# A recommendation tower's last unit: gram and pairs handled tile by tile, with transposes on TensorE meanwhile

**Trace summary.** How to read it: one execution, slowest core, us unless ns; L and a number is a source line. 1 busy time by engine, 2 the same in 40 slices (tenths; PEclk the granted TensorE clock), 3 DMA queues, 4 the chain that set the end, 5 groups by cost and what they waited for, 6 DMA issues and landing times.

```text
span 384.0 us, 14390 instructions
## 1 busy us (share of the span) xinstructions
PE 332.1 (86%) x6272; PEld 317.8 (83%) x6272; DVE 188.4 (49%) x702; ACT 213.7 (56%) x303; POOL 254.6 (66%) x264
## 2 busy tenths in 40 slices
PE   0768769669889999999899979999999999999747
PEld 0768658659879998998799969999899989998747
DVE  0869642676417851587128721576248822850111
ACT  3477542766337842785258813785378626873212
POOL 5877777777777777777777777777777777600000
PEclk9996996898999999999999989999999999999958
DMA  7996742853225532553345522553354424400220
GB/s 191 248 237 176 199 159 67 267 173 105 85 72 204 158 106 71 194 149 97 80 151 149 160 80 72 199 152 103 86 189 124 127 59 171 125 0 5 103 75 1
DMA packets 33123, 49.64 MB, mean 129 GB/s; under 512 B 18275, under 2 KB 19939, under 8 KB 33061
## 3 DMA queue, kind: packets, MB, share of 16 engines
q1 hardware_dynamic: 23977, 31.75, 26.8%
q0 software_dynamic: 8192, 16.79, 16.4%
q10 hardware_dynamic: 891, 0.18, 0.2%
HBM read 38.21 MB, written 10.49 MB: 127 GB/s over the span
## 4 chain that ended last, share of the span: by engine, by line
PE 49%; POOL 33%; issue 12%; DMA 3%; ACTq 1%; ACT 1%; DVE 0%; SPq 0%
POOL emb L305 33%; PE op L586 21%; PE wp L595 12%; PE gp L615 8%; PE tp L604 4%; DMA emb<-in_tbl,idx 1%; DMA scratch<-gram 1%; PE wp L690 1%; ACTq L174 1%; DMA idx<-in_ids 1%; PE op L628 0%; PE op L629 0%; PE op L630 0%; PE tp L628 0%; PE tp L630 0%
## 5 line engine op out<-in xcount | busy, mean ns | idle before, releaser
L305 POOL DMA_INDIRECT emb<-in_tbl,idx x256 | 253.8, 992 | 79.5 <-issue 76.8
L586 PE MATMUL op<-hot,tab_hi 125*128 125x256 f32 x640 | 170.7, 302 | 27.2 <-DVE hot L342 25.0
L342 DVE TENSOR_SCALAR hot<-idx_hot 125x256 fp32r<-125x256 f32 x640 | 148.8, 303 | 74.5 <-PE op L586 64.7
L586 PE MATMUL op<-hot,tab_lo 125*128 125x256 f32 x640 | 163.9, 292 | 0.9 <-issue 0.9
L586 PEld LDWEIGHTS op<-hot,tab_hi 125*128 125x128 f32 x640 | 127.7, 200 | 30.3 <-DVE hot L342 15.1
L586 PEld LDWEIGHTS op<-hot,tab_lo 125*128 125x128 f32 x640 | 128.0, 200 | 1.1 <-issue 1.1
L422 ACT ACTIVATE embT<-tp 128x512 f32<-128x512 f32 x64 | 83.6, 1310 | 0.5 <-PE tp L604 0.5
L422 ACT ACTIVATE embT<-op 128x256 f32<-128x256 f32 x80 | 55.5, 694 | 30.0 <-PE op L586 28.9
L615 PE MATMUL gp<-embT 128*32 128x27 f32 x4096 | 54.4, 197 | 13.0 <-issue 8.7
L615 PEld LDWEIGHTS gp<-embT 128*32 128x32 f32 x4096 | 45.9, 111 | 22.1 <-issue 17.7
L422 ACT ACTIVATE gram<-gp 128x432 f32<-128x432 f32 x32 | 30.2, 944 | 58.3 <-PE gp L615 58.3
(11 more groups left out here) (87 smaller groups left out, 253.1 us busy)
## 6 DMA issues: line engine op xcount, KB each, us to landing
idx_hot<-in_ids_hot SPq DMA_DIRECT2D x40, 256.0 KB
scratch<-gram SPq DMA_DIRECT2D x8, 864.0 KB
emb<-in_tbl,idx POOLq DMA_INDIRECT x256
scratch<-gram SPq DMA_DIRECT2D x8, 416.0 KB
spare<-scratch SPq DMA_DIRECT2D x83, 27.0 KB
emb<-in_tbl SPq DMA_DIRECT2D x4, 448.0 KB
gram<-in_tbl SPq DMA_DIRECT2D x3, 448.0 KB
spare<-in_tbl SPq DMA_DIRECT2D x3, 448.0 KB
```

What stands on the lines that cost most here:

```text
L305: nc.gpsimd.indirect_dma_start(emb[t][:, f, :], None, tables[f], bass.IndirectOffsetOnAxis(ap=idx[:, u * TILES + t, f:f + 1], axis=0),).th ...
L342: last = nc.vector.tensor_scalar(hot[n % 2][:, c, :], ids_of, float(c), None, ALU.is_equal)
L586: last = nc.tensor.matmul(op[n % 2][:, 0:N], part_of[:, k, c, :], hot[n % 2][:, c, :], start=(c == 0 and part_of is tab_hi), stop=(c == VC ...
```

**Old kernel.**

- time, median of 3 runs: 389.03 us (387.62 to 390.66)
- the profiled execution's own time, its span: 385.76 us, 384.0 us
- mean granted TensorE clock: 0.955
- PE busy, ACT busy, DVE busy in the span: 332.1, 213.7, 188.4 us
- last unit: the second gram part of tile 0 is in `gram`: 351.66 us
- last unit: the fourth gram part is in `gram`: 361.61 us
- last unit: ScalarE begins to round chunk 0, 1, 2: 369.51, 370.54, 371.27 us
- end of the last result copy: 382.05 us

**Computes.**

```python
# e: one row of each of 26 tables per sample, (2048, 26, 128)
combined = jnp.concatenate([dense_output[:, None, :], e], axis=1)        # 27 vectors of 128
interactions = jnp.einsum('bfd,bgd->bfg', combined, combined)           # gram, 27 x 27 per sample
z = jnp.concatenate([dense_output, interactions[:, iu, ju]], axis=1)    # 351 pairs above the diagonal
h = jnp.concatenate([z, dense_output], axis=1)                          # 607 wide
h = jnp.maximum(h @ W_top1 + b_top1, 0.0)                               # to 512
h = jnp.maximum(h @ W_top2 + b_top2, 0.0)                               # to 256
y = h @ W_top3                                                          # to 1
```

**Patch.** For the last unit alone, `gram` is laid out tile by tile. The gram of tile 0 is written as soon as its two parts are there, and its pairs are read by SyncE; the same follows for tile 1, whose reads are shared by SyncE and ScalarE. Tile 0's pairs are cut into high and low parts in one instruction each, tile 1's by chunk. Behind `last_dense` TensorE gets 54 transposes of the identity into banks whose contents nobody reads before they are overwritten.

```diff
--- before.py
+++ after.py
@@ -142,6 +142,7 @@
         gp_free = [sem(f"gp_free{b}") for b in range(2)]
         s_scratch = sem("s_scratch")
         s_pairs = [sem(f"s_pairs{c}") for c in range(ZC)]
+        s_pairs_tile_1 = [sem(f"s_pairs_tile_1_{c}") for c in range(ZC)]
         pairs_hi_done = sem("pairs_hi_done")
         pairs_cut = sem("pairs_cut")
         dense_hi_done = sem("dense_hi_done")
@@ -175,12 +176,24 @@
                           bass.AP(scratch.tensor, (f * FX + f + step) * R, [[(FX + 1) * R, n], [32 * FX * R, J], [1, R]])
                           ).then_inc(s_pairs[c], 16)
 
+        def read_last(eng, read, t, semaphore):
+
+            step, f, n, c, at = read
+            eng.dma_start(pairs[at:at + n, c, :].rearrange("p (j t q) -> p j t q", j=J, t=TILES)[:, :, t, :],
+                          bass.AP(scratch.tensor, f * FX * R + t * FX * Q + (f + step) * Q,
+                                  [[FX * R + Q, n], [32 * FX * R, J], [1, Q]])).then_inc(semaphore, 16)
+
+        def last_gram(t):
+
+            return flat(gram[:, :, :])[:, t * F * Q:(t + 1) * F * Q].rearrange("p (f q) -> p f q", q=Q)
+
         T_AFTER = {0: (0, 0), 1: (0, 1), 2: (0, 2), 3: (0, 3), 4: (1, 0), 5: (1, 1), 6: (1, 2), 7: (1, 3)}
         T_FIRST = {1: (0, 0), 2: (0, 1), 4: (0, 2), 5: (0, 3), 7: (1, 0), 9: (1, 1)}
         T_LATE = [(1, 2), (1, 3)]
         FLOAT_AFTER = {1: 2, 3: 3, 5: 4}
         PIECE_AFTER = {0: 2, 1: 3, 2: 4, 3: 5}
         PAIRS_AFTER = 7
+        WARM = 54
         assert NC == 5
 
         block = ctx.enter_context(nc.Block())
@@ -237,8 +250,31 @@
             def read_pairs(u):
                 wait(sp, pairs_cut, u)
                 sp.wait_ge(s_scratch, (u + 1) * 32)
-                for read in READS if u + 1 < U else READS[0::2]:
+                for read in READS:
                     read_step(sp, read)
+
+            def write_last(t):
+                for b in range(2):
+                    sp.wait_ge(gp_free[b], (U - 1) * TILES + t + 1)
+                if t == 0:
+                    for c in range(ZC):
+                        sp.wait_ge(s_pairs[c], (U - 1) * READS_OF[c] * 16)
+                src = last_gram(t).rearrange("p f q -> p (f q)")
+                at = t * FX * Q
+                sp.dma_start(bass.AP(scratch.tensor, at, [[FX * R, P], [1, F * Q]]), src).then_inc(s_scratch, 16)
+                sp.dma_start(bass.AP(scratch.tensor, at + F * Q, [[FX * R, P], [1, STEP * Q]]),
+                             src[:, 0:STEP * Q]).then_inc(s_scratch, 16)
+
+            def last_unit():
+                write_last(0)
+                sp.wait_ge(pairs_cut, U - 1)
+                sp.wait_ge(s_scratch, U * 32)
+                for read in READS:
+                    read_last(sp, read, 0, s_pairs[read[3]])
+                write_last(1)
+                sp.wait_ge(s_scratch, (U + 1) * 32)
+                for read in READS[0::2]:
+                    read_last(sp, read, 1, s_pairs_tile_1[read[3]])
 
             sp.dma_start(flat(idx[:, :, :]), ids).then_inc(s_idx, 16)
             load_chunk(0, 0)
@@ -269,8 +305,10 @@
 
             for u in range(U):
                 load_chunk(u + 2, 0)
-                if u + 1 < U:
-                    load_dense(u + 1)
+                if u + 1 == U:
+                    last_unit()
+                    break
+                load_dense(u + 1)
                 write_gram(u)
                 if u == 0:
                     load_piece(3)
@@ -324,6 +362,10 @@
         last_2 = gp
         last_3 = wp
 
+        def of_tile(a, chunks, t):
+
+            return a[0:ZP + 1, chunks, :].rearrange("p c (j t q) -> p (c j) t q", j=J, t=TILES)[:, :, t, :]
+
         def chunk_rows(c):
             return slice(0, ZP + (c == ZC - 1))
 
@@ -370,11 +412,16 @@
                 dve.wait_ge(dense_hi_done, u + 1)
                 nc.vector.tensor_tensor(dense_lo[:, :], src, dense_hi[:, :].bitcast(fp32), ALU.subtract).then_inc(dense_cut, 1)
 
-            def cut_chunk(c):
-                dve.wait_ge(pairs_hi_done, U + c)
-                rows = chunk_rows(c)
-                nc.vector.tensor_tensor(pairs_lo[rows, c, :], pairs[rows, c, :], pairs_hi[rows, c, :].bitcast(fp32),
-                                        ALU.subtract).then_inc(pairs_cut, 1)
+            def cut_tile_0():
+                dve.wait_ge(pairs_hi_done, U)
+                nc.vector.tensor_tensor(of_tile(pairs_lo, slice(0, ZC), 0), of_tile(pairs, slice(0, ZC), 0),
+                                        of_tile(pairs_hi, slice(0, ZC), 0).bitcast(fp32), ALU.subtract)
+
+            def cut_tile_1(c):
+                dve.wait_ge(pairs_hi_done, U + c + 1)
+                nc.vector.tensor_tensor(of_tile(pairs_lo, slice(c, c + 1), 1), of_tile(pairs, slice(c, c + 1), 1),
+                                        of_tile(pairs_hi, slice(c, c + 1), 1).bitcast(fp32), ALU.subtract
+                                        ).then_inc(pairs_cut, 1)
 
             def cut_last_h(m):
                 dve.wait_ge(h_hi_done, 2 * (U - 1) + m + 1)
@@ -401,8 +448,9 @@
                     cut_h(u - 1, 1)
                 cut_dense(u)
                 if u + 1 == U:
+                    cut_tile_0()
                     for c in range(ZC):
-                        cut_chunk(c)
+                        cut_tile_1(c)
                     for m in range(M1):
                         cut_last_h(m)
                     break
@@ -464,7 +512,8 @@
                     act.wait_ge(s_scratch, u * 32)
                 act.wait_ge(gp_full[b], u * TILES + t + 1)
                 at = t * Q + b * QB
-                copy(gram[:, :, at:at + QB].rearrange("p f r -> p r f"),
+                to = gram[:, :, at:at + QB] if u + 1 < U else last_gram(t)[:, :, b * QB:(b + 1) * QB]
+                copy(to.rearrange("p f r -> p r f"),
                      gp[b][:, 0:QB * F].rearrange("p (q f) -> p q f", f=F)).then_inc(gp_free[b], 1)
 
             def cut_pairs(u):
@@ -473,10 +522,14 @@
                 wait(act, l1_full, 2 * u)
                 copy(flat(pairs_hi[:, :, :]), flat(pairs[0:ZP + 1, :, :])).then_inc(pairs_hi_done, 1)
 
-            def cut_chunk(c):
-                act.wait_ge(s_pairs[c], U * READS_OF[c] * 16)
-                rows = chunk_rows(c)
-                copy(pairs_hi[rows, c, :], pairs[rows, c, :]).then_inc(pairs_hi_done, 1)
+            def cut_tile_0():
+                for c in range(ZC):
+                    act.wait_ge(s_pairs[c], U * READS_OF[c] * 16)
+                copy(of_tile(pairs_hi, slice(0, ZC), 0), of_tile(pairs, slice(0, ZC), 0)).then_inc(pairs_hi_done, 1)
+
+            def cut_tile_1(c):
+                act.wait_ge(s_pairs_tile_1[c], READS_OF[c] * 16)
+                copy(of_tile(pairs_hi, slice(c, c + 1), 1), of_tile(pairs, slice(c, c + 1), 1)).then_inc(pairs_hi_done, 1)
 
             def last_tower():
                 for m in range(M1):
@@ -530,12 +583,12 @@
                     hidden_2(u - 1)
                     gram_out(u, 1, 1)
                     result(u - 1)
-                    act.wait_ge(pairs_cut, u)
-                    act.wait_ge(s_scratch, (u + 1) * 32)
+                    cut_tile_0()
+                    act.wait_ge(s_scratch, (U + 1) * 32)
                     for read in READS[1::2]:
-                        read_step(act, read)
+                        read_last(act, read, 1, s_pairs_tile_1[read[3]])
                     for c in range(ZC):
-                        cut_chunk(c)
+                        cut_tile_1(c)
                     break
                 gram_out(u, 0, 0)
                 if u:
@@ -634,6 +687,13 @@
                 for m in range(M1):
                     cols = slice(m * P, (m + 1) * P)
                     three(last_1[m][:, 0:N], wd_hi[:, cols], wd_lo[:, cols], dense_hi[:, :], dense_lo[:, :], True, False)
+
+            def keep_busy():
+
+                for b in range(2):
+                    pe.wait_ge(gp_free[b], U * TILES)
+                for i in range(WARM):
+                    nc.tensor.transpose(gp[i % 2][:, 0:P], ident[:, :], ident[:, :])
 
             def last_tower():
                 for c in range(ZC):
@@ -708,6 +768,7 @@
                     grams(u, 1, 1)
                     layer_3(u - 1)
                     last_dense()
+                    keep_busy()
                     break
                 grams(u, 0, 0)
                 if u:
```

**Predicted.** The last unit's end was taken to be set by a gram write-and-read round trip before TensorE's 36 products. A shorter write and full clock, less the transposes' delay, gave 4.6 us, tempered for stalls: 384.7 us, range 383.2 to 387.4.

**After the run.** New time over old: 0.9892, so faster.

| | before | changed kernel |
|---|---|---|
| median of 5 runs | 389.03 us (386.29 to 391.86) | 383.02 us (382.87 to 385.22) |
| ratio, 95% interval | | 0.9892 (0.9853 to 0.9932) |
| profiled execution, its span | 385.76 us, 384.0 us | 385.22 us, 383.4 us |
| mean granted TensorE clock | 0.955 | 0.968 |

A forecast was written before the change was run, and what follows sets the result against it.

The forecast's parts named there:

- TensorE's clock in the last first layer: Last unit: the clock should stay full through the 36 first-layer products, at 0.114 us each, ending at 373.1.
- The write: Last unit's gram write, bound by its bytes: half written behind 361.6, so 1.6 us off, landing at about 364.7.
- nothing won there, as assumed: Last unit's reads behind the gram write: they keep their number and their runs, so nothing is taken off.
- The transposes' own price: The 54 transposes occupy TensorE from 363.0 to about 368.95, delaying the first-layer products by some 0.3 us.
- the gain without the full clock: Last unit: if TensorE's clock isn't full, only about 1.8 us would be won.
- the early write and reads of tile 0 cost nothing: Last unit: tile 0's write and 15 issues end near 360.5, before the last gram part at 361.6, so cost nothing.
- The sum of 4.6 us: Layer 2 of the last unit begins about 4.6 us earlier than at 377.71, with nothing behind it changed.
- the few tenths that I took off it for stalls: Deduction from the 4.6 us for stalls in TensorE's issue and in the DMA queues.
- The way to slower that I had named: Transposes don't hold the clock: products start 1.0 us later at half clock, 390.1 us; chance 0.05 of slower by over 1%.

**Why the prediction was right, and the term it left out.**

I had forecast 384.7 us, 4.3 us below 389.03. The changed kernel took 383.02 us as a median, 6.0 us less and just under the 383.2 at which my range began; the ratio, 0.9892 (0.9853 to 0.9932), gives a gain of 4.2 us, or 384.8 us against the 389.03. The forecast was right in the mechanism: the write became shorter and the clock stayed up. That it fits to 0.1 us is partly luck: the interval is 3 us wide, the two profiles give 3.55 us for the last unit, and one cost was missing from the sum.

**The main cause is TensorE's clock in the last first layer.** Before the change TensorE stood idle for 7.3 us between the dense products and the first pairs, the granted clock went from 1.00 to 0.50 (2.4 to 1.2 GHz), and the 36 products took 7.27 us. In the changed kernel the 54 transposes run up to the products, the clock stays at 1.00, and they take 4.20 us: 3.07 us, the larger part. The transposes put alone into the kernel before, with nothing split, kept the clock at 1.00 as well, shortened the stretch behind the fourth and last gram part by 2.79 us, and gave a ratio of 0.9943 (0.9906 to 0.9980), 2.2 us. The split alone left the clock falling to 0.50; it shortened that stretch by 2.52 us and gave 0.9956 (0.9920 to 0.9991), 1.7 us, net of what it cost ahead of it. By these two intervals alone the timed runs don't say which part is the larger; the profiles do.

**The write: 1.6 us, as forecast.** From the launch of the second gram DMA to the first read it was 4.2 us with both tiles and 2.62 us with one, 2.61 in the kernel with the split alone and 4.08 in the one with the transposes alone. The number of reads behind the last write was the same, with half the bytes in each, and ScalarE's own seven took 3.17 us to issue against 3.12: nothing won there, as assumed.

**The transposes' own price: 0.36 us, forecast 0.3.** They took 5.89 us for 54 and ended at 372.80, with the first pairs cut at 372.44. Against the split alone the products began 0.31 us later behind the fourth gram part (7.41 and 7.10 us).

**The parts overlap.** By themselves the split and the transposes shorten the stretch behind the fourth gram part by 2.52 and 2.79 us, 5.31 together; both at once give 4.37, read from one execution of each kernel. The split alone already won 0.9 us in the products, because the clock came back sooner in them (6.37 us against 7.27), and only without transposes can that be won. I had put the gain without the full clock at 1.8 us. In that stretch it was 2.5.

**The step that failed: that the early write and reads of tile 0 cost nothing.** They are off the path as far as data goes, but they cost 0.8 us ahead of it. In the third gram part TensorE stands for 0.69 us before the change and for 1.53 us behind it, waiting for nothing that the profile shows. It was 1.52 us with the split alone, 0.70 us with the transposes alone, and 0.68 us when the early write of the changed kernel was held back by 3.8 us. The stretches show what stands between: a small packet of 16 KB, which the queues list as instructions, moved at about 353.5 us before the change, 2.6 us ahead of TensorE's restart at 356.15; in the changed kernel it moved at 357.7, right behind the 0.66 MB of the early write, 2.2 us ahead of the restart at 359.94. In all six kernels the restart came 2.1 to 2.7 us behind such a packet. So it is shown that the early write causes the longer gap; that it does so by holding up this packet, and that the packet feeds TensorE, is my reading of the order and not something that a row states. The reads of tile 0 didn't end 1 us before the last gram part either: the first went out 4.7 us after the write's launch, not 3, and the issues ended at 365.41, level with the fourth gram part at 365.39. Nearly all of this write had drained by 357.6, but its last packet moved only at about 358.7, behind the instruction packet; the same write held back by 3.8 us let its first read go after 2.8 us. Why that one packet came late stays open. The sum of 4.6 us had no term for this 0.8 us; the few tenths that I took off it for stalls covered about a third of it.

**The way to slower that I had named** was that transposes don't hold the clock. From the rows of the kernel before, the time would then have been 390.1 us. It didn't happen: while TensorE ran the 54 transposes for 5.9 us, the clock was 1.00 all the way and behind them, in the changed kernel and in the one with the transposes alone. No run shows whether transposes would bring it up again from 0.50. The Trainium skill, "TensorE: Matmul & The Clock Gate", Part 4: PE-mode transpose, says that the full clock doesn't engage for transpose mode; the 1.00 measured here over 5.9 us of transposes differs from it and decides. The trace calls the instructions MATMUL and doesn't show whether they run in the page's mode.

**How many are needed.** With 27 transposes instead of 54 in the changed kernel, TensorE was idle for 2.79 us before the products, and the clock fell at 371.0, 0.3 us after they had begun; the stretch behind the fourth gram part took 17.72 us instead of 16.09, and the ratio was 0.9948 (0.9914 to 0.9982), an interval that overlaps slightly with that of the changed kernel. With 54 and tile 0's write held back, the products began 2 us behind the transposes, and the clock fell 1.2 us into them. With an idle stretch of 1.3 us (the transposes alone) it held. I had thought that less idle time than the 3.3 us before the fall in the old kernel would do, and that was wrong.

Left open: the size of the early write's cost in the timed runs. It was 0.8 us in two profiles, with the transposes and without them. The kernel with the write held back doesn't tell: its ratio, 0.9942 (0.9884 to 0.9999), is too wide, and its reads came too late. In the profile with 27 transposes the gap was 1.80 us and the clock fell behind it, which cost another 1.6 us in the previous unit's layer 2; how often that happens wasn't measured.

**What to carry to other kernels.**

Where TensorE waits for a round trip through memory before its last work, look at the granted clock of that work: here filler that nobody reads, running right up to it, was worth 2.8 us of the last stretch alone (2.2 us in the timed runs, between 0.8 and 3.7) and cost 0.3 us together with the split. End the filler close to the arrival of the data, since half of it left the products at half clock, and too much of it only delays them. And when a large transfer is moved into a quiet stretch, look for gaps in issue there: the early write moved 0.66 MB out of the way of the end, won 1.6 us there, and held TensorE up by 0.8 us earlier on.

**What the runs showed that I had not expected.**

- The clock fell while TensorE was already busy again. In the kernel with 27 transposes the products began at 370.69 and the clock went to 0.50 at about 371.0; with tile 0's write held back they began at 373.11 and it fell at about 374.3. The idle stretches just ahead of the products were only 2.8 and 2.0 us.
- It came back at very different times: 6.2 us into the products after 7.3 us of idle (before the change), 4.2 us after 5.6 us (the split alone), 3.7 us after 2.8 us (27 transposes), 4.6 us after 2.0 us (tile 0's write held back). So the length of the wait alone doesn't order them, and these runs give no rule.
- A gram write that kept the DMA engines busy for some 2 us (share 0.98 and 382 GB/s in its middle) went with a longer stand of TensorE, which has no part in the transfer. Such a stand shows up as "issue", with no engine named as its cause.
